# Two low-by-low products left out, a merged bias product, and a new order of the first units

### Which function is being tuned?

```python
def bi_wkv(r, k, v, w, u, time_emb):                 # k = v = f, time_emb = cond
    tf = sigmoid(sum(time_emb, -1))
    decay = exp(-exp(w)) * (0.5 + 0.5 * tf)
    ek, ekv = exp(min(k, 30)), exp(min(k, 30)) * v
    nf, df = forward scans  a = a * decay + (ekv, ek)
    nb, db = the same scans backward
    euk = exp(min(u + k, 30))
    base = sigmoid(r) * (nf + nb - ekv + euk * v) / max(df + db - ek + euk, 1e-8)
    return base * (0.8 + 0.2 * tf)

def attention(y, W_K, W_Q, W_V, W_O):
    k, q, v = (einsum(W, y) for each of 16 heads)
    attn = softmax(causal_mask(q k^T) / sqrt(128))
    return einsum(W_O, attn v)

def experts(y, gate_w, expert_w, expert_b):
    gates = softmax of the two largest logits of y gate_w^T, zero elsewhere
    return sum over e of gates[e] * (y expert_w[e] + expert_b[e])

x = x + attention(bi_wkv(x, f, f, w, u, cond), ...)
x = x + experts(bi_wkv(x, f, f, w2, u2, cond), ...)
```

### Which lines change?

Scores: the first 128 queries get their high part times high and low keys as before; the low part of the queries now meets the high keys alone, 128 columns where it met 256. Values: the last matmul (low part of v, second half of the keys) takes the high part of the probabilities alone, 128 columns for 256. The gates are written three times side by side, so that one transpose gives 40 rows, and high by high, high by low and low by high of the bias product become one matmul of 40 rows (five groups of eight, two of them zero). The small inputs come in one load for two, two small operations on the decay move from VectorE to GpSimd, one reciprocal of the prologue is cut in two, the tables are retimed, and units 0 to 8 and the last units are written out in a new order on TensorE.

```diff
     1: (("xd", 0, "M"), ("xn", 0, "E"), ("gd", 1, "M"), 
-        ("gn", 2, "M"), ("den", 2, "E"), ("r0", 3, "M"), ("r1", 4, "M"), ("y", 4, "E")),
+        ("gn", 2, "V"), ("den", 3, "M"), ("r0", 3, "V"), ("r1", 4, "M"), ("y", 5, "M")),
...
 REFILL_POOL = (
-    ("o", 0, 0, 4, "M"),
-    ("o", 0, 1, 5, "M"),
+    ("o", 0, 0, 2, "E"),
+    ("o", 0, 1, 6, "E"),
     ("qk", 1, 0, 0, "M"),
-    ("qk", 1, 1, 1, "M"),
-    ("v", 1, 0, 2, "M"),
+    ("qk", 1, 1, 0, "M"),
+    ("v", 1, 0, 0, "M"),
...
-    expert_b = sb("expert_b", [2 * E, C], F32)
-    bias_lo = sb("bias_lo", [E, C], F32)
-    bias = sb("bias", [2 * E, C], F32R)
+    expert_b = sb("expert_b", [5 * E, C], F32)
+    bias = sb("bias", [5 * E, C], F32R)
...
+        def rests(w):
+            pool.wait_ge(pre_dve, 3 + 2 * w)
+            pool.tensor_scalar(rest[:, w], decay[:, w], -1.0, 1.0, ALU.mult, ALU.add).then_inc(rested, 1)
+            pool.tensor_scalar(decay_one[:, w], decay[:, w], 1.0, None, ALU.add).then_inc(rested, 1)
+            pool.wait_ge(rested, 2 + 3 * w)
+            pool.tensor_tensor(rest[:, w], rest[:, w], decay_one[:, w], ALU.mult).then_inc(rested, 1)
...
-        act.dma_start(temb[:], ap["temb"]).then_inc(in_temb, 16)
-        act.dma_start(wu[:], ap["wu"]).then_inc(in_wu, 16)
-        act.wait_ge(in_wu, 16)
+        act.dma_start(small[:], ap["small"]).then_inc(in_small, 16)
+        act.wait_ge(in_small, 16)
...
-        def rests(w):
-            dve.tensor_scalar(rest[:, w], decay[:, w], -1.0, 1.0, ALU.mult, ALU.add).then_inc(pre_dve, 1)
-            dve.wait_ge(pre_dve, 4 + 4 * w)
-            dve.scalar_tensor_tensor(rest[:, w], decay[:, w], 1.0, rest[:, w], ALU.add, ALU.mult).then_inc(pre_dve, 1)
...
-            dve.wait_ge(gate_step, n + GATE_STEPS - 1)
-            dve.tensor_tensor(gates_two[:, b, :, 1], gates[:, b], gsec[:], ALU.add).then_inc(gate_step, 1)
             dve.wait_ge(gate_step, n + GATE_STEPS)
-            dve.tensor_tensor(gates[:, b], gates[:, b], gsec[:], ALU.add).then_inc(gates_done, 1)
+            for t in range(TT):
+                first, second = (x[:, t:t + 1].to_broadcast([P, 3, E]) for x in (gfirst, gsec))
+                ins = dve.tensor_tensor(gates_wide[:, b % 3, t, 0:5:2], first, second, ALU.add)
+            ins.then_inc(gates_done, 1)
...
         first_product(0)
-        first_reciprocal(1)
+        first_reciprocal(1, slice(0, P))
         first_y_low(0)
+        first_reciprocal(1, slice(P, T))
         first_product(1)
...
-            for q, part in enumerate((qk_hi, qk_lo)):
-                pe.matmul(psS[k][:, 0:T], part[:, k, 0:P], qk[:, k, :, T:T + P], start=q == 0, stop=q == 1)
+            pe.matmul(psS[k][:, 0:T], qk_hi[:, k, 0:P], qk[:, k, :, T:T + P], start=True, stop=False)
+            pe.matmul(psS[k][:, 0:P], qk_lo[:, k, 0:P], qk_hi[:, k, T:T + P], start=False, stop=True)
...
-            pe.matmul(second, v_lo[:, i % 2, 1, heads], pT[:, k, :, 0:P], start=False, stop=True).then_inc(pv_done, 1)
+            pe.matmul(psZ[:, P:T], v_lo[:, i % 2, 1, heads], pT[:, k, 0, 0:P], start=False, stop=True).then_inc(pv_done, 1)
...
-                pe.matmul(psB[:, t * C:(t + 1) * C], gT_hi[:, tokens], bias[:], start=False, stop=False)
-                ins = pe.matmul(psB[:, t * C:(t + 1) * C], gT_lo[:, tokens], bias[0:E], start=False, stop=t == TT - 1)
+                ins = pe.matmul(psB[:, t * C:(t + 1) * C], gT[:, tokens], bias[:], start=False, stop=t == TT - 1)
...
-        for u in range(55):
+        scores(0)
+        project_qk(2)
+        turn(0)
+        scores(1)
+        project_qk(3)
+        project_v(0, 0)
+        project_qk(4)
+        scores(2)
+        project_v(0, 1)
+        scores(3)
+        turn(1)
+        values(0)
...
+        for u in range(9, 55):
```

More of the change, by code:

```diff
@@ L54 @@
 COND_DVE_AT = {
[7 rows of a table removed]
[7 rows of a table added]
 }
 COND_ACT_AT = {
[3 rows of a table removed]
[3 rows of a table added]
     4: (("exps", 19, "M"), ("sxd", 21, "E"), ("sxn", 22, "E")),
[3 rows of a table removed]
[3 rows of a table added]
 }
 COND_POOL_AT = {
[7 rows of a table removed]
[7 rows of a table added]
 }
 REFILL_ACT = (
-    ("qk", 1, 0, -1, "E"),
+    ("qk", 1, 0, 0, "E"),
     ("qk", 1, 1, 0, "E"),
-    ("v", 1, 0, 1, "E"),
-    ("qk", 1, 2, 2, "E"),
-    ("v", 1, 1, 2, "E"),
+    ("v", 1, 0, 1, "M"),
+    ("qk", 1, 2, 1, "E"),
+    ("v", 1, 1, 1, "M"),
     ("qk", 1, 3, 3, "E"),
-    ("o", 1, 0, 8, "E"),
+    ("o", 1, 0, 9, "M"),
     ("o", 1, 1, 9, "E"),
     ("qk", 2, 0, 25, "E"),
-    ("qk", 2, 1, 26, "E"),
+    ("qk", 2, 1, 26, "M"),
     ("v", 2, 0, 26, "E"),
     ("qk", 2, 2, 27, "E"),
-    ("v", 2, 1, 27, "E"),
+    ("v", 2, 1, 26, "E"),
     ("qk", 2, 3, 29, "E"),
     ("o", 2, 0, 33, "E"),
-    ("o", 2, 1, 34, "E"),
+    ("o", 2, 1, 34, "M"),
     ("qk", 3, 0, 34, "E"),
     ("qk", 3, 1, 35, "E"),
[L102 to L108, removed]
+    ("qk", 3, 2, 38, "M"),
+    ("qk", 3, 3, 40, "M"),
+    ("v", 3, 0, 38, "E"),
+    ("v", 3, 1, 41, "E"),
+    ("o", 3, 0, 42, "M"),
+    ("o", 3, 1, 42, "E"),
+    ("v", 4, 0, 47, "E"),
     ("v", 4, 1, 49, "E"),
-    ("qk", 4, 0, 50, "E"),
+    ("qk", 4, 0, 51, "E"),
     ("qk", 4, 1, 51, "E"),
[L112 to L115, removed]
+    ("qk", 4, 2, 51, "E"),
+    ("qk", 4, 3, 52, "E"),
+    ("o", 4, 0, 52, "E"),
+    ("o", 4, 1, 57, "E"),
 )
 REFILL_POOL = (
-    ("o", 0, 0, 4, "M"),
-    ("o", 0, 1, 5, "M"),
+    ("o", 0, 0, 2, "E"),
+    ("o", 0, 1, 6, "E"),
     ("qk", 1, 0, 0, "M"),
-    ("qk", 1, 1, 1, "M"),
-    ("v", 1, 0, 2, "M"),
+    ("qk", 1, 1, 0, "M"),
+    ("v", 1, 0, 0, "M"),
     ("qk", 1, 2, 3, "M"),
     ("v", 1, 1, 3, "M"),
-    ("qk", 1, 3, 4, "M"),
+    ("qk", 1, 3, 3, "E"),
     ("o", 1, 0, 9, "M"),
@@ L128 @@
     ("qk", 2, 0, 26, "M"),
-    ("qk", 2, 1, 27, "M"),
-    ("v", 2, 0, 27, "M"),
+    ("qk", 2, 1, 26, "M"),
+    ("v", 2, 0, 28, "M"),
     ("qk", 2, 2, 28, "M"),
-    ("v", 2, 1, 28, "M"),
-    ("qk", 2, 3, 30, "M"),
-    ("o", 2, 0, 34, "M"),
+    ("v", 2, 1, 30, "M"),
+    ("qk", 2, 3, 32, "M"),
+    ("o", 2, 0, 33, "M"),
     ("o", 2, 1, 35, "M"),
     ("qk", 3, 0, 35, "M"),
-    ("qk", 3, 1, 36, "M"),
+    ("qk", 3, 1, 38, "M"),
     ("qk", 3, 2, 38, "M"),
-    ("qk", 3, 3, 41, "M"),
-    ("v", 3, 0, 42, "M"),
+    ("qk", 3, 3, 41, "E"),
+    ("v", 3, 0, 41, "E"),
     ("v", 3, 1, 43, "M"),
-    ("o", 3, 0, 44, "M"),
+    ("o", 3, 0, 43, "M"),
     ("o", 3, 1, 46, "M"),
-    ("v", 4, 0, 49, "M"),
+    ("v", 4, 0, 49, "E"),
     ("v", 4, 1, 50, "M"),
-    ("qk", 4, 0, 51, "M"),
-    ("qk", 4, 1, 52, "M"),
+    ("qk", 4, 0, 52, "E"),
+    ("qk", 4, 1, 52, "E"),
     ("qk", 4, 2, 53, "M"),
-    ("qk", 4, 3, 54, "M"),
-    ("o", 4, 0, 55, "M"),
-    ("o", 4, 1, 56, "M"),
+    ("qk", 4, 3, 54, "E"),
+    ("o", 4, 0, 56, "M"),
+    ("o", 4, 1, 59, "E"),
 )
-ADD_AT = ((9, "M"), (13, "M"), (17, "M"), (21, "M"), (25, "M"), (29, "M"), (33, "M"), (37, "M"), (41, "M"), (45, "M"), (49, "M"), (53, "M"), (57, "M"), (61, "M"))
+ADD_AT = ((8, "M"), (14, "M"), (17, "M"), (21, "M"), (25, "M"), (30, "M"), (33, "M"), (36, "E"), (41, "M"), (44, "V"), (49, "M"), (53, "V"), (58, "M"), (61, "M"))
 SHARES_ACT = (0, 1, 2, 3)
-GATE_STEPS = 15
+GATE_STEPS = 14
 LOGITS_AT = {59: 0, 62: 1}
@@ L175, in build @@
     fT = sb("fT", [P, B, CB, T], F32)
-    wu = sb("wu", [P, 4, CB], F32)
-    temb = sb("temb", [TD, B], F32)
+    small = sb("small", [P, 4 * CB + B], F32)
+    wu, temb = small[:, 0:4 * CB].rearrange("p (n c) -> p n c", n=4), small[0:TD, 4 * CB:4 * CB + B]
     ones = sb("ones", [TD, P], F32)
     gate_w = sb("gate_w", [P, CB, E], F32)
-    expert_b = sb("expert_b", [2 * E, C], F32)
-    bias_lo = sb("bias_lo", [E, C], F32)
-    bias = sb("bias", [2 * E, C], F32R)
+    expert_b = sb("expert_b", [5 * E, C], F32)
+    bias = sb("bias", [5 * E, C], F32R)
     identf = sb("identf", [P, P], F32)
@@ L193, in build @@
     decay = sb("decay", [P, 2, CB, B], F32)
+    decay_one = sb("decay_one", [P, 2, CB, B], F32)
     rest = sb("rest", [P, 2, CB, B], F32)
@@ L196, in build @@
     num2 = sb("num2", [P, B, CB, T], F32)
+    bias_lo = num2[0:E, B - 1, 0]
     y_hi = sb("y_hi", [P, B, CB, T], F32R)
@@ L228, in build @@
     gsec = sb("gsec", [P, TT, E], F32)
[L230 to L234, removed]
+    gfirst = sb("gfirst", [P, TT, E], F32)
+    gates_wide = sb("gates_wide", [P, 3, TT, 5, E], F32)
+    gT = w_hi[0:5 * E, (GROUPS - 1) % 2, SLOT_Q, 0, 0:T]
     acc = fT
@@ L248, in build @@
     psB = psV
-    psG = psV[0:2 * E, 0:T]
+    psG = psV[0:5 * E, 0:T]
     psL = psT[:, 3 * P:3 * P + TT * E]
     ts = psO[:, 0:B]
-    in_temb, in_wu, in_late = sem("in_temb"), sem("in_wu"), sem("in_late")
+    in_small, in_late = sem("in_small"), sem("in_late")
     in_f0, in_f1, in_f23, in_x0, in_x1, in_x23 = (sem(f"in_{n}") for n in ("f0", "f1", "f23", "x0", "x1", "x23"))
@@ L256, in build @@
     consts, const_step, ones_set, tsummed = sem("consts"), sem("const_step"), sem("ones_set"), sem("tsummed")
```

(189 more changed lines are left out.)

3 lines of the change are left out of this document (1 added, 2 removed), and 40 rows, old and new, of tables (COND_ACT_AT, COND_DVE_AT, COND_POOL_AT).

### Where does the old version spend its time?

The page is one execution under the profiler, slowest core; times in us unless marked ns, Lnnn a source line. Parts: engine busy times, 40 slices in busy tenths (PEclk is TensorE's granted clock), DMA queues, the critical chain, the costliest instruction groups (busy, mean ns, idle before and its releaser), DMA issues.

```text
span 364.9 us, 7428 instructions
## 1 busy us (share of the span) xinstructions
PE 345.2 (95%) x2404; PEld 319.2 (87%) x2404; DVE 317.6 (87%) x889; ACT 256.0 (70%) x685; POOL 217.1 (60%) x227
## 2 busy tenths in 40 slices
PE   0997789999999999999999999999999999999997
PEld 0786689998999999999999999999999988888885
DVE  4988999999899989999999999999756794979865
ACT  5869888878878868896989797888777865321000
POOL 4866777854756477977876877788763345211000
PEclk9998999999999999999999999999999999999999
DMA  4560027010000000050010013100000000000000
GB/s 148 203 224 4 0 59 233 19 44 1 2 0 3 1 2 0 10 165 3 12 47 3 0 46 132 58 2 0 3 2 1 2 1 2 0 29 2 30 31 29
DMA packets 4613, 14.13 MB, mean 39 GB/s; under 512 B 848, under 2 KB 1888, under 8 KB 3936
## 3 DMA queue, kind: packets, MB, share of 16 engines
q1 hardware_dynamic: 4352, 13.66, 11.3%
q10 hardware_dynamic: 224, 0.01, 0.0%
HBM read 12.60 MB, written 1.05 MB: 37 GB/s over the span
## 4 chain that ended last, share of the span: by engine, by line
PE 80%; DVE 11%; ACT 3%; issue 2%; ACTq 0%; DVEq 0%
PE psQK L1065 9%; PE psQK L1067 9%; PE psQK L1066 9%; PE psT L1135 5%; PE psO L1065 4%; PE psO L1067 4%; PE psO L1066 4%; PE psS L1065 4%; PE psS L1067 4%; PE psS L1066 4%; PE psV L1065 4%; PE psZ L1148 4%; PE psS L1121 4%; PE psV L1067 3%; PE psV L1066 3%; DVE tiles L741 2%
## 5 line engine op out<-in xcount | busy, mean ns | idle before, releaser
L413 POOL TENSOR_SCALAR prob<-prob,rsum 128x256 f32<-128x256 f32 x60 | 56.8, 947 | 51.4 <-DVE rsum L865 51.2
L625 ACT ACTIVATE prob<-prob,ntop 128x256 f32<-128x256 f32 (+1 forms) x128 | 57.2, 449 | 23.7 <-DVE ntop L857 23.3
L1065 PE MATMUL psQK<-y_hi,w_hi 128*128 128x256 f32 x256 | 72.5, 283 | 1.0 <-DVE y_lo L789 0.5
L1067 PE MATMUL psQK<-y_hi,w_lo 128*128 128x256 f32 x256 | 72.3, 282 | 0.0
L1066 PE MATMUL psQK<-y_lo,w_hi 128*128 128x256 f32 x256 | 72.2, 282 | 0.0
L419 POOL TENSOR_TENSOR z_lo<-z_lo,z_two 128x256 fp32r<-128x256 f32 x64 | 48.1, 751 | 35.4 <-DVE z_lo L883 35.4
L378 POOL TENSOR_TENSOR w_lo<-raw,w_hi 128x512 fp32r<-128x512 f32 x40 | 53.9, 1358 | 3.6 <-ACT w_hi L485 3.5
L1065 PEld LDWEIGHTS psQK<-y_hi,w_hi 128*128 128x128 f32 x256 | 48.8, 191 | 2.8 <-POOL w_lo L378 0.9
L869 DVE TENSOR_TENSOR qk<-psQK,qk 128x512 fp32r<-128x512 f32 x64 | 43.3, 677 | 7.7 <-ACT qk L613 7.7
L1066 PEld LDWEIGHTS psQK<-y_lo,w_hi 128*128 128x128 f32 x256 | 48.7, 190 | 1.1
L1067 PEld LDWEIGHTS psQK<-y_hi,w_lo 128*128 128x128 f32 x256 | 48.8, 190 | 0.0
(11 more groups left out here) (163 smaller groups left out, 1039.9 us busy)
## 6 DMA issues: line engine op xcount, KB each, us to landing
raw<-in_weights SPq DMA_DIRECT2D x5, 1024.0 KB, 6.5
raw<-in_weights SPq DMA_DIRECT2D x10, 512.0 KB, 4.4
out<-fT SPq DMA_DIRECT2D x8, 128.0 KB, 1.7
fT<-in_fT SPq DMA_DIRECT2D x2, 256.0 KB, 5.5
xT<-in_xT SPq DMA_DIRECT2D x2, 256.0 KB, 6.6
fT<-in_fT SPq DMA_DIRECT2D x1, 512.0 KB, 5.4
xT<-in_xT SPq DMA_DIRECT2D x1, 512.0 KB, 6.4
temb<-in_temb ACTq DMA_DIRECT2D x1, 1.0 KB, 3.4
```

The costliest lines, as they stand in the source:

```text
L413: pool.tensor_scalar(prob[:, k, P:3 * P], prob[:, k, P:3 * P], rsum[:, k, 1:2], None, ALU.mult).then_inc(shared, 1)
L625: ins = act.activation(prob[:, k, lo:hi], prob[:, k, lo:hi], ACT.Exp, scale=-1.0, bias=ntop[:, k, q:q + 1], accum_out=ssum[:, k, q:q + 1])
L1065: pe.matmul(out, ah, bh, start=first and k == 0, stop=False)
L1067: ins = pe.matmul(out, al, bh, start=False, stop=last and k == n - 1)
```

### How long did it take before?

| | |
|---|---|
| median of 3 runs | 366.67 us |
| profiled execution, time | 366.76 us |
| profiled execution, span | 364.9 us |
| TensorE matmul (PE) busy | 345.2 us, 95% |
| TensorE weight load (PEld) busy | 319.2 us, 87% |
| VectorE (DVE) busy | 317.6 us, 87% |
| ScalarE (ACT) busy | 256.0 us, 70% |
| GpSimd (POOL) busy | 217.1 us, 60% |

### Faster or slower?

The kernel now needs 1.4% less time.

The changed kernel takes 361.44 us (median of 4 runs, 361.37 to 361.56) against 366.72 us before: 0.986 times the time, with a 95% interval of 0.9849 to 0.9872, or 5.3 us less.

What follows compares the result with a forecast made beforehand. TensorE was taken to bound the kernel from the first blocks on, VectorE close behind and setting the pace before. Gains of 3 + 1 + 1.5 = 5.5 us gave 361.2 us, range 356.5 to 364.8.

Steps and rivals of the forecast that it cites:

- three terms of the sum: Whole kernel: 3 us from shortened matmuls, 1 from the bias product, 1.5 from prologue, order and tables; 5.5 us together.
- the 128 shortened matmuls: Second scores and last values matmul in each of 64 units, columns halved: 3 us gained, between 2.6 and 7.7.
- a floor: Eight-column logits matmuls take 0.10 us each, weights seeming to set the pace; at that floor the shortened matmuls gain 2.6 us.
- the price of 0.02 us per matmul: Scores and values: saving per shortened matmul, from 0.12 us to the 0.10 us floor; 128 x 0.02 gives 2.6 us.
- would cap the gain: Steady blocks, 200 to 240 us: VectorE has just 1.4 us in 40 to follow a faster TensorE.
- The bias product: Tail, TensorE almost without a gap: one matmul of 0.12 us fewer for each of eight tiles, about 1.0 us gained.
- The new order and the smaller VectorE load: Prologue, first units and tables: work moves between waits, an estimated 1.5 us gained because VectorE is nearly full there.
- 5.4 us of TensorE's waits: From 14 to 62 us: waits on v_lo, pT and first scores of 2.7, 1.9 and 0.8 us, only partly recoverable.
- The strongest way to the other side: Retimed tables delay qk or pT releases: 0.2 us waits in 40 units, 8 us, about 369 us; chance of slower 0.04.

### Why was the prediction right, and why its terms were not?

361.2 us was predicted and 361.44 us was measured, but of the three terms of the sum one was too large by about 2 us and one too small by about 2 us. That the total came so close is luck: the two errors cancel.

The main cause of the 5.3 us, and its largest part, is the retimed order of work between the engines. With tables, first units and last units put back as before, the kernel took 363.60 us: 2.2 us of the gain. Within that, TensorE's order of the first nine units is worth 0.55 us when put back alone beside the new tables, putting the tables back as well brings it to 1.9 us, and the last units' order adds 0.3 us, which is within the spread of the runs. The shortened matmuls bring 0.9 to 1.04 us, the merged bias product 0.75, and 1.4 us are left for the rest of the edit.

The prediction gave the 128 shortened matmuls 3 us, near a floor that it read from logits matmuls of 8 columns taking 0.10 us each. The reading was right in kind and too generous in size. Put back to 256 columns alone, the scores' matmul costs 0.33 us and the values' 0.71 us; the two shortened in the kernel before saved 0.9 us. The step that failed is the price of 0.02 us per matmul: measured over 64 matmuls each, it was 0.011 us in the values and 0.005 us in the scores. The loads of weights in the trace start 0.11 to 0.12 us apart whether the matmul between them has 128 columns or 256, so the short matmul takes 0.06 us in the chain and its successor 0.17 in place of 0.12. Leaving the short matmul out of the scores altogether saved 3.8 us. The Trainium skill, "TensorE: Matmul & The Clock Gate", section "LDWEIGHTS (loading the stationary operand)", says that a load takes the number of weight columns divided by 1.2 ns; for 128 columns that is an estimated 107 ns, and the trace's 0.11 to 0.12 us between loads agrees for the fp32r weights. The Trainium skill, on the same page, section "Back-to-back issue gap", gives 81 ns for a matmul of 128 columns in a stream; 128 matmuls cheaper by 0.12 - 0.081 = 0.039 us would be an estimated 5.0 us, and the 0.9 to 1.04 us measured do not agree.

What stands behind the short matmul decides what it saves. Where transposes follow, the first takes 0.12 to 0.13 us in place of the 0.17 of another successor. The faster load of its weights (142 ns in the records against 192, with the next load 0.05 us behind it against 0.13) is the likely reason. With the scores' short matmul placed ahead of a transpose in 46 units the kernel took 360.27 us, 1.2 us less than the changed kernel; by the starts of the values in the traces 1.0 us of it is due to the new order, 0.02 us per unit.

The prediction also held that VectorE, busy 38.63 of 40 us, would cap the gain. In the steady stretch of the changed kernel it did not: TensorE has no recorded wait from 62 to 320 us. It does so when TensorE is relieved by more: without the short scores matmul 7 us were to be had by the chain's pieces and 3.8 came. The full 0.12 us per unit came up to about 180 us; from there on 0.02 us did, with 1.2 us of recorded waits for the low parts of v, which VectorE makes.

The bias product was given 1.0 us for eight matmuls of 0.12. Eight more matmuls of the same kind cost 0.75 us. This term was right to a quarter.

The new order and the smaller VectorE load were given 1.5 us, as a part of 5.4 us of TensorE's waits between 14 and 62 us. They brought 2.2 us by the order, and 1.4 us more stay for the rest of the edit, 3.6 us together. The step that failed is the sizing: only waits up to 62 us were counted, and a part taken of them by judgement. Those waits hardly shrank (7.1 us before, 6.2 after); waits from 62 to 100 us on v_lo and z_lo, 1.2 us, went away as well, and neither number by itself tells what an order is worth. Where the 1.4 us lie was not shown by a run of its own. The first scores start at 20.82 us against 20.85, so not ahead of them. Set beside the kernel before with the short matmuls alone, the kernel with every order put back gains 0.95 us between the values of units 7 and 11. There four small operations on the decay had taken 1.0 us of VectorE ahead of a low part of v, and the change moved two of them two units earlier and two to GpSimd.

The strongest way to the other side, retimed tables that hold back a release, did not happen here. That such a loss can be as large as feared is shown by two further moves on top of the kernel of 360.27 us: the output product ahead of the values in a quarter of the units cost 2.3 us, and behind the transposes 7.2 us.

### What carries over to other kernels?

Before counting columns, look at the starts of the weight loads: where they are evenly spaced, a shorter matmul saves little (0.005 to 0.011 us each here, of the 0.06 that its columns promise), while one matmul fewer saved up to its whole slot of 0.12 us. A matmul too short for the load behind it did better ahead of one whose weights load faster, here a transpose. In a pipeline with two engines near full, price an order by putting it back, since waits named in a profile move more than they vanish.

### What did the runs show of the hardware?

The load of 128x128 weights is recorded at 142 ns ahead of a transpose of float32 and at about 190 ns ahead of the projections, scores and values in fp32r; the logits' loads in float32 took 191 ns too, so the type alone does not set the two apart. And a matmul of 512 columns that follows the base's 256-column bias products takes 0.43 to 0.44 us in the chain, against 0.23 for its like, in both kernels; the merged product of 40 rows has this just as the two products of 16 and 8 rows had. Its cause was not tried.
